# A two-layer attention, MoE and FFN kernel: queries ahead of keys, packed inputs, a ten-step router and a fifth split group

## The chip, the cores and the metric

One Trainium2 chip, eight cores, one program on each. Every core works on one of the eight batch entries and reads all the weights itself; there is no exchange between cores. The time is device microseconds of the slowest core.

## The reference

Per core the input is x [128, 256] (tokens by channels) and a context of the same shape. All is fp32.

```
x = x + attn0(layernorm(x), ctx, mask)   # 16 query heads, 4 key/value heads of 128; q and k rms-normed
x = x + moe(layernorm(x))                # 32 experts of 96, top 8, cut at 0.8 of their sum
x = x + attn1(layernorm(x), ctx)         # 16 heads of 16, int8-like rounding of x, wq, o, wp
x = x + ffn(layernorm(x))                # hidden 1024, ternary weights, rounded inputs

# router of the moe
probs = softmax(x @ gate_weight.T);  top_vals, top_idx = top_k(probs, 8)
renorm = top_vals / sum(top_vals);   cum = cumsum(renorm)
num_keep = min(sum(cum < 0.8) + 1, 8)
rw = top_vals * (arange(8) < num_keep);  rw = rw / sum(rw)
out = sum over experts of (silu(x @ Wg) * (x @ Wu)) @ Wd * weight of the expert

# ffn weights
w_dq = clip(round(w / mean(|w|)), -1, 1) * mean(|w|)
```

## The kernel before

The program is written by engine: each has one queue of instructions, whose order is fixed by hand, and semaphores between them. SyncE (SP) only issues transfers. TensorE does all products, VectorE (DVE) and ScalarE (ACT) copy, scale and normalise, GpSimd (POOL) makes powers and some products of its own. All weights are loaded in advance, in the order of SP's queue.

Start. x, ctx_t, wk0, wq0, cols (biases and norms, 26 columns), wq1, mask, wq2, wq3, wv0, four parts of wo, wkv1, gate_t, wqp, gate_w and val_w (1 MB each, of the FFN), eight groups wm of the MoE (1.125 MB each), out_w and the biases are loaded in this order; ctx_t and the row bk come from ACT's queue. VectorE normalises x (`moments`, `normed`). TensorE runs 11 filler products (`keep_clock(WARM_START)`, line 338, two instructions each, as every fp32 product), transposes xn (`turn`, line 332), adds the row bk to bank SA (line 347), runs another filler, computes the keys on top (line 352), and then the queries of four groups of four heads (`queries(g)`, line 363), between which stand sums of squares, scores, values, `turn_probs`, `attend` and `out_projection`. The keys are squared, summed and scaled in `key_sums` and `scale_keys`, and transposed in `turn_keys`, behind `queries(2)`.

Sizes of the FFN's weights. `sizes(j)` on ScalarE sums the absolutes of gate_w (0), val_w (1), out_w (2), the first two behind `keep_probs(3)`; `weight_sizes` on TensorE adds them over partitions, `gammas` on VectorE inverts them, `raw_wf` scales and rounds on ScalarE, `clipped_wf` and `ternary_wf` finish on VectorE.

MoE. The router is a chain on VectorE (lines 870 to 892), each step behind the one before it (`chained`). 32 experts are done in eight groups g of four. `gate_up(g)` (line 525) is one product of fp32, or for g >= LEAD = 4 three products of fp32r halves (lines 517 to 519): ScalarE writes the high part (`high_gate_up`), VectorE the low one (`low_gate_up`, line 916). `down(g)` is fp32 (line 548), or split likewise for the groups of SPLIT_DOWN (1, 3, 4, 5, 6; lines 556 to 558), with `high_down`, `low_down`, and `keep_hidden`, `low_hidden` (line 926) for the hidden. ScalarE's `silus(g)` and VectorE's `weighed_gate_times_up(g)` (line 901) make h, which TensorE turns (`turn_hidden`). TensorE's order is gate_up(0) to (2), then turn_hidden(g), gate_up(g + 3), down(g).

Behind the MoE stand layer 1's attention and the FFN. Its first steps are a norm on VectorE, `raw_wf(2)` and `diag` (line 1246) on ScalarE.

Of the kernel before, what the change touches and what calls it, by code (L numbers as in the profile page):

```python
# [50 lines left out]
LEAD = 4  # L51
AHEAD = 3
SPLIT_DOWN = (1, 3, 4, 5, 6)
# [3 lines left out]
WARM_START, WARM_KEYS, WARM_QUERY, WARM_MAXIMA, WARM_NORM, WARM_PROBS, WARM_OUT, WARM_HIDDEN = 11, 1, 8, 1, 9, 2, 6, 10  # L57
# [13 lines left out]
x_in ctx_in cols_in mask_in bk_in wk_in wv_in gate_in wkv1_in wqp_in bias1_in wf_in0 wf_in1 wf_in2 out_stored  # L71
# [17 lines left out]
def build(nc, io, out):  # L89
    with ExitStack() as ctx:  # L90
# [13 lines left out]
        x = sb("x", [P, D])  # L104
        ctx_t = sb("ctx_t", [P, KC, S])
        cols = sb("cols", [P, COLS])
        mask = sb("mask", [P, S])
        gate_t = sb("gate_t", [P, KC, NE])
        wkv1 = sb("wkv1", [P, KC, 2 * D])
# [35 lines left out]
        wq = sb("wq", [P, NKV0, KC, GH * HD0])  # L145
# [25 lines left out]
        r_ex = sb("r_ex", [P, NE])  # L171
        r_sum = sb("r_sum", [P, 1])
        r_inv = sb("r_inv", [P, 1])
        top = sb("top", [P, TOPK])
        tsum = sb("tsum", [P, 2])
        tinv = sb("tinv", [P, 2])
        share = sb("share", [P, TOPK])
        cum = sb("cum", [P, TOPK])
        kept = sb("kept", [P, TOPK])
        left = sb("left", [P, TOPK])  # L180
# [41 lines left out]
        r_prob = sb("r_prob", [P, NE + TOPK])  # L222
# [63 lines left out]
        def turned_bank(g):  # L286

            return bank[0] if g >= LEAD and g % 2 == 0 else bank[TURN]

        def down_place(g):  # L290

            if g < LEAD:
                return wdh[:, :], wdl[:, :]
            i, half = divmod(g - LEAD, 2)
            at = slice(half * WDN, (half + 1) * WDN)
            return wgh[:, i, at], wgl[:, i, at]
# [6 lines left out]
        def _(sp):  # L303
            sp.dma_start(x[:, :], io["x"]).then_inc(s["x_in"], 16)
            sp.dma_start(wkv0[:, 0], io["wk0"]).then_inc(s["wk_in"], 16)
            for g in range(NKV0):
                sp.dma_start(wq[:, g], io["wq"][g]).then_inc(wq_in[g], 16)
                if g == 0:
                    sp.dma_start(cols[:, :], io["cols"]).then_inc(s["cols_in"], 16)
                if g == 1:  # L310
                    sp.dma_start(mask[:, :], io["mask"]).then_inc(s["mask_in"], 16)
            sp.dma_start(wkv0[:, 1], io["wv0"]).then_inc(s["wv_in"], 16)
            for g in range(NKV0):
                sp.dma_start(wo[:, heads(g), :], io["wo"][:, heads(g), :]).then_inc(wo_in[g], 16)
            sp.dma_start(wkv1[:, :, :], io["wkv1"]).then_inc(s["wkv1_in"], 16)
            sp.dma_start(gate_t[:, :, :], io["gate_t"]).then_inc(s["gate_in"], 16)
            sp.dma_start(wqp[:, :, :], io["wqp"]).then_inc(s["wqp_in"], 16)
            for j in range(2):
                sp.dma_start(wf[:, j, :], io[("gate_w", "val_w")[j]]).then_inc(s[f"wf_in{j}"], 16)
# [9 lines left out]
        def _(pe):  # L329
# [12 lines left out]
            keep_clock(WARM_START, bank[QA])  # L342
            pe.wait_ge(s["ident"], 2)
            pe.wait_ge(s["xn1"], 1)
            turn(bank[TURN], xn, KC, "x1_turned")
            pe.wait_ge(s["bk_in"], 16)
            nc.tensor.matmul(bank[SA], ones[:, :], bk_row[:, :], start=True, stop=False)
            keep_clock(WARM_KEYS, bank[QA])
            pe.wait_ge(s["ctx_in"], 16)
            pe.wait_ge(s["wk_in"], 16)  # L350
            for c in range(KC):
                last = nc.tensor.matmul(bank[SA], ctx_t[:, c, :], wkv0[:, 0, c, :], start=False, stop=c == KC - 1)
            last.then_inc(s["keys0"], 1)
# [83 lines left out]
            queries(0)  # L437
            queries(1)
# [22 lines left out]
            out_projection(1, 0, GH)  # L461
            attend(3)
            out_projection(2, 0, GH)
            out_projection(3, 0, GH)
            values1()
# [5 lines left out]


# [13 lines left out]
            pe.wait_ge(s["scores_read"], NKV0)  # L486
            weight_sizes(0, 2)
# [4 lines left out]
            pe.wait_ge(s["gate_in"], 16)  # L492
# [36 lines left out]
            def turn_hidden(g):  # L529
# [4 lines left out]
                if g == LEAD:  # L534
                    pe.wait_ge(s["weighed"], LEAD + 2)
                if 1 <= g < LEAD:
                    wait_kept(pe, g - 1)
                if g > LEAD:
                    wait_kept(pe, g - 2)
# [23 lines left out]
            for g in range(NG - AHEAD):  # L563
                turn_hidden(g)
                gate_up(g + AHEAD)
                if g == LEAD:
                    turn_hidden(LEAD + 1)
                down(g)
# [123 lines left out]
        def _(dve):  # L692
# [43 lines left out]
            nc.vector.memset(bk_row[:, :], 0.0).then_inc(s["bk_zeroed"], 1)  # L736
            dve.wait_ge(s["x_in"], 16)
# [3 lines left out]
            dve.wait_ge(s["cols_in"], 16)  # L741
# [26 lines left out]
            def masked_scores(g):  # L768
                dve.wait_ge(s["scores"], g + 1)
                dve.wait_ge(s["q_norm"], g + 1)  # L770
                if g == 0:
                    dve.wait_ge(s["mask_in"], 16)
# [43 lines left out]

            key_sums()
            keep_queries(0)
            scale_keys()
            keep_queries(1)  # L820
# [21 lines left out]
            keep_out(2)  # L842
            keep_out(3)
# [9 lines left out]
            def gammas(n, at):  # L853
                dve.wait_ge(s["gamma_made"], n)
                chained(nc.vector.tensor_scalar(gamma[:, at], bank[SB][:, at], 1.0 / (D * HIDDEN), 1e-5, ALU.mult, ALU.max))
                nc.vector.reciprocal(ginv[:, at], gamma[:, at]).then_inc(s["gamma_ready"], 1)

# [4 lines left out]
            gammas(1, slice(0, 2))  # L862
# [4 lines left out]
            nc.vector.memset(r_prob[:, NE:], -1.0)  # L867
# [3 lines left out]
            nc.vector.tensor_tensor(r_max[:, :], r_max[:, :], rstd[:, 1:2], ALU.mult).then_inc(s["r_max"], 1)  # L871
            dve.wait_ge(s["ex"], 1)
            chained(nc.vector.reciprocal(r_inv[:, :], r_sum[:, :]))
            chained(nc.vector.tensor_scalar(r_prob[:, 0:NE], r_ex[:, :], r_inv[:, 0:1], None, ALU.mult))
            chained(nc.vector.max(top[:, :], r_prob[:, 0:NE]))
            chained(nc.vector.tensor_reduce(tsum[:, 0:1], top[:, :], AX_X, ALU.add))
            chained(nc.vector.tensor_scalar(tsum[:, 0:1], tsum[:, 0:1], 1e-12, None, ALU.max))
            chained(nc.vector.reciprocal(tinv[:, 0:1], tsum[:, 0:1]))
            chained(nc.vector.tensor_scalar(share[:, :], top[:, :], tinv[:, 0:1], None, ALU.mult))
            chained(nc.vector.tensor_tensor_scan(cum[:, :], share[:, :], share[:, :], 0.0, ALU.add, ALU.bypass))  # L880
            nc.vector.tensor_copy(kept[:, 0:1], top[:, 0:1])
            nc.vector.tensor_copy(find[:, 0:1], top[:, 0:1])
            nc.vector.tensor_scalar(left[:, 1:], cum[:, 0:TOPK - 1], THRESHOLD, 1.0, ALU.is_lt, ALU.subtract)
            chained(nc.vector.scalar_tensor_tensor(kept[:, 1:], cum[:, 0:TOPK - 1], THRESHOLD, top[:, 1:], ALU.is_lt, ALU.mult))
            nc.vector.tensor_tensor(find[:, 1:], kept[:, 1:], left[:, 1:], ALU.add)
# [554 lines left out]
```

## Time and profile before

| | us |
|---|---|
| three runs | 107.99, 109.70, 109.74 (median 109.70) |
| the profiled execution | 108.2 |
| its span on the slowest core (core 3) | 106.1 |
| the spans of the cores | 104.8 to 106.1 |
| TensorE busy, of the span | 98.0 |
| VectorE, ScalarE, GpSimd busy | 71.6, 67.6, 26.6 |

A span runs from the first to the last instruction of a core. The engines work side by side, so the busy times don't add up to it.

### The profile page before, as it was taken

The page shows a single profiled execution, that of the slowest core. Times are in us where ns is not written, and L with a number is a line of the kernel's source. Part 1 is how long each engine was busy: PE and PEld are TensorE (multiplying, and loading weights), DVE is VectorE, ACT ScalarE, POOL GpSimd, SP SyncE. Part 2 cuts the span into 40 slices and gives each one's busy share as a digit, 9 for nine tenths or more (in the row PEclk, how much of TensorE's full clock was granted, in tenths as well). Part 3 has the DMA queues.
Part 4 walks back from the last instruction along what each step waited for, and adds up shares of the span by engine and source line. Part 5 has one row for each costly group of instructions (what it writes and reads, how often), then busy time and mean ns, then how long its engine had stood idle before and what let it go on. Part 6 is the DMA issues. An engine that isn't in the chain of part 4 may idle for free.

```text
span 106.1 us, 1802 instructions; the slowest of 8 cores (104.8 to 106.1 us)
## 1 busy us (share of the span) xinstructions
PE 98.0 (92%) x620; PEld 79.8 (75%) x620; DVE 71.6 (67%) x204; ACT 67.6 (64%) x137; POOL 26.6 (25%) x36
## 2 busy tenths in 40 slices
PE   5969999999999999999999999997998899798990
PEld 5944999978876688755679999996785689673860
DVE  2210552694888625388999999989477787781971
ACT  1310244088883991799994948889986995564640
POOL 2030321235735400210000000005027999022000
PEclk9999999999999999999999999999999999999998
DMA  0989999999999999999999988200000000000001
GB/s 8 230 243 301 345 324 363 312 280 288 378 354 311 323 358 357 358 340 316 361 340 344 329 294 278 89 0 0 0 0 6 0 0 3 0 0 6 0 0 49
DMA packets 4330, 20.93 MB, mean 197 GB/s; under 512 B 737, under 2 KB 1249, under 8 KB 2786
## 3 DMA queue, kind: packets, MB, share of 16 engines
q1 hardware_dynamic: 4176, 20.69, 60.0%
q10 hardware_dynamic: 146, 0.13, 0.4%
q8 instruction: 5, 0.08, 0.3%
q14 instruction: 3, 0.02, 0.1%
HBM read 20.69 MB, written 0.13 MB: 196 GB/s over the span
## 4 chain that ended last, share of the span: by engine, by line
PE 73%; DVE 11%; ACT 6%; DMA 6%; issue 2%; DVEq 0%; ACTq 0%
PE psum L525 10%; PE psum L363 7%; PE psum L417 7%; PE psum L332 6%; DMA bk_row<-in_bk 6%; ACT prob L1260 4%; PE psum L410 4%; PE psum L548 4%; PE psum L394 4%; PE psum L383 3%; PE psum L519 3%; PE psum L517 3%; PE psum L518 3%; PE psum L338 2%; PE psum L370 2%
## 5 line engine op out<-in xcount | busy, mean ns | idle before, releaser
L338 PE MATMUL psum<-ones 128*128 128x128 f32 x96 | 14.7, 313 | 1.1 <-DVE ones L735 1.1
L338 PEld LDWEIGHTS psum<-ones 128*128 128x128 f32 x96 | 13.7, 224 | 2.3 <-issue 1.1
L525 PE MATMUL psum<-wm,xn_t 128*128 128x384 f32 x32 | 10.7, 489 | 0.0
L525 PEld LDWEIGHTS psum<-wm,xn_t 128*128 128x128 f32 x32 | 5.9, 190 | 3.7
L1104 ACT ACTIVATE prob<-sc,nmax 128x128 f32<-128x128 f32 x16 | 6.2, 391 | 3.2 <-DVE nmax L783 3.2
L901 DVE SCALAR_TENSOR_TENSOR h<-psum,comb,silu 128x96 f32<-128x96 f32 x32 | 7.9, 310 | 0.3 <-ACT silu L1177 0.2
L363 PEld LDWEIGHTS psum<-xn_t,wq 128*128 128x128 f32 x64 | 7.5, 192 | 0.5 <-issue 0.5
L363 PE MATMUL psum<-xn_t,wq 128*128 128x128 f32 x64 | 7.7, 276 | 0.0
L417 PE MATMUL psum<-wo,o_t 128*128 128x256 f32 x32 | 7.6, 380 | 0.0
L916 DVE TENSOR_TENSOR wgl<-wm,wgh 128x768 fp32r<-128x768 f32 x8 | 7.4, 953 | 0.0
L777 DVE SCALAR_TENSOR_TENSOR sc<-psum,q_norm,mask 128x128 f32<-128x128 f32 x16 | 4.5, 344 | 4.0 <-PE psum L394 4.0
L1177 ACT ACTIVATE silu<-psum,rstd 128x384 f32<-128x384 f32 x8 | 4.6, 581 | 3.4 <-PE psum L519 3.2
L417 PEld LDWEIGHTS psum<-wo,o_t 128*128 128x128 f32 x32 | 5.8, 190 | 1.1 <-issue 0.5
L1330 POOL TENSOR_TENSOR q_norm<-q_eps,neg_half 128x4 f32<-128x4 f32 x4 | 4.0, 1008 | 9.5 <-DVE q_eps L765 9.5
L1365 POOL MEMSET units<- 128x96 f32 x1 | 0.2, 178 | 24.8 <-DVE h L901 24.8
L1193 ACT ACTIVATE wgh<-wm 128x768 fp32r<-128x768 f32 x8 | 6.3, 844 | 0.0
L1205 ACT ACTIVATE wf<-wf,ginv 128x2048 f32<-128x2048 f32 x3 | 6.0, 1999 | 0.0
L517 PE MATMUL psum<-wgh,xh 128*128 128x384 f32 x16 | 5.7, 356 | 0.0
L519 PE MATMUL psum<-wgh,xl 128*128 128x384 f32 x16 | 5.4, 335 | 0.0
L518 PE MATMUL psum<-wgl,xh 128*128 128x384 f32 x16 | 5.4, 335 | 0.0
L1314 POOL TENSOR_TENSOR rstd<-vpe,neg_half 128x1 f32<-128x1 f32 x3 | 1.7, 557 | 13.6 <-DVE vpe L708 8.1
L1260 ACT ACTIVATE prob<-psum,nmax 128x128 f32<-128x128 f32 x16 | 4.4, 396 | 0.9 <-DVE nmax L979 0.9
(256 smaller groups left out, 245.7 us busy)
## 6 DMA issues: line engine op xcount, KB each, us to landing
wm<-in_wm SPq DMA_DIRECT2D x8, 1152.0 KB, 29.9
wq<-in_wq SPq DMA_DIRECT2D x4, 512.0 KB, 8.8
wo<-in_wo SPq DMA_DIRECT2D x4, 512.0 KB, 12.6
bias<-in_bias SPq DMA_DIRECT2D x1, 1408.0 KB, 36.6
wf<-in_gate_w SPq DMA_DIRECT2D x1, 1024.0 KB, 19.2
wf<-in_val_w SPq DMA_DIRECT2D x1, 1024.0 KB, 21.7
wf<-in_out_w SPq DMA_DIRECT2D x1, 1024.0 KB, 35.6
wkv<-in_wk SPq DMA_DIRECT2D x1, 512.0 KB, 6.5
```

What stands on the lines that cost most here:

```text
L332: last = nc.tensor.transpose(to[:, c * P:(c + 1) * P], src[:, c * P:(c + 1) * P], ident[:, :])
L338: nc.tensor.matmul(to[:, 0:P], ones[:, :], ones[:, :], start=True, stop=True)
L363: last = nc.tensor.matmul(q_bank[g % 2][:, r * S:(r + 1) * S], wq[:, g, c, r * HD0:(r + 1) * HD0], xn_t[:, 0, c, :], start=c == 0, stop=c ...
L417: last = nc.tensor.matmul(bank[ACC][:, 0:D], o_t[:, g % 2, r * S:(r + 1) * S], wo[:, h, :], start=h == 0, stop=h == NH0 - 1)
L517: nc.tensor.matmul(to, xh[:, c, :], high, start=c == 0, stop=False)
L518: nc.tensor.matmul(to, xh[:, c, :], low, start=False, stop=False)
L519: last = nc.tensor.matmul(to, xl[:, c, :], high, start=False, stop=c == KC - 1)
L525: last = nc.tensor.matmul(gu_bank[g % 3][half][:, 0:GW], xn_t[:, 1, c, :], wm[:, g, at:at + GW], start=c == 0, stop=c == KC - 1)
L901: last = nc.vector.scalar_tensor_tensor(h0[:, g % 3, at], gu_bank[g % 3][1][:, at], comb[:, g * EG + e:g * EG + e + 1], silu[:, g % 2, at] ...
L916: nc.vector.tensor_tensor(wgl[:, g % 2, at], wm[:, g, at], wgh[:, g % 2, at].bitcast(F32), ALU.subtract).then_inc(s["wgu_lo"], 1)
L1193: nc.scalar.activation(wgh[:, g % 2, at], wm[:, g, at], ACT.Copy).then_inc(s["wgu_hi"], 1)
L1260: last = nc.scalar.activation(prob1[:, h, :], src, ACT.Exp, bias=nmax1[:, h:h + 1])
```

## The change

- The transfers: x, ctx_t and cols become one (`first`); mask goes with wq3, gate_t with wkv1. SP's order is now first, wq0, wk0, wq1, wq2, wq3 and mask, gate_w, wv0, val_w, wkv1 and gate_t, wqp, wo, wm and the rest. ACT issues bk only; its row is zeroed by GpSimd.
- TensorE's start: 6 fillers, the bk row, turn(xn), 2 fillers, queries(0), keys, queries(1). The orders on VectorE and ScalarE follow.
- `sizes(0)` stands behind squares(2), `sizes(1)` in front of keep_probs(3), weight_sizes(0, 2) behind out_projection(1), gammas(1) behind keep_out(2), raw_wf(0) behind k1.
- The router works on the exponentials without dividing by their sum, in ten chained steps; Silu's table is loaded behind the router's exponential; low_x stands in front of the wait for it.
- LEAD is 3: gate_up(3) is split too. down(6) is no longer. The orders on VectorE and ScalarE are written anew.

```diff
-LEAD = 4
+LEAD = 3
 AHEAD = 3
-SPLIT_DOWN = (1, 3, 4, 5, 6)
+PAIRED = 4
+SPLIT_DOWN = (1, 3, 4, 5)
...
-WARM_START, WARM_KEYS, WARM_QUERY, ... = 11, 1, 8, 1, 9, 2, 6, 10
+WARM_START, WARM_FIRST, WARM_QUERY, ... = 6, 2, 8, 1, 9, 2, 6, 10
...
-            sp.dma_start(x[:, :], io["x"]).then_inc(s["x_in"], 16)
+            sp.dma_start(first[:, :], io["first"]).then_inc(s["first_in"], 16)
+            sp.dma_start(wq[:, 0], io["wq"][0]).then_inc(wq_in[0], 16)
             sp.dma_start(wkv0[:, 0], io["wk0"]).then_inc(s["wk_in"], 16)
-            for g in range(NKV0):
+            for g in range(1, NKV0 - 1):
                 sp.dma_start(wq[:, g], io["wq"][g]).then_inc(wq_in[g], 16)
...
+            sp.dma_start(wq_mask[:, (NKV0 - 1) * KC * GH * HD0:], io["wq_mask"]).then_inc(wq_in[NKV0 - 1], 16)
+            sp.dma_start(wf[:, 0, :], io["gate_w"]).then_inc(s["wf_in0"], 16)
             sp.dma_start(wkv0[:, 1], io["wv0"]).then_inc(s["wv_in"], 16)
+            sp.dma_start(wf[:, 1, :], io["val_w"]).then_inc(s["wf_in1"], 16)
+            sp.dma_start(wkv1_gate[:, :], io["wkv1"]).then_inc(s["wkv1_in"], 16)
+            sp.dma_start(wqp[:, :, :], io["wqp"]).then_inc(s["wqp_in"], 16)
             for g in range(NKV0):
                 sp.dma_start(wo[:, heads(g), :], io["wo"][:, heads(g), :]).then_inc(wo_in[g], 16)
...
             keep_clock(WARM_START, bank[QA])
+            pe.wait_ge(s["bk_in"], 16)
+            nc.tensor.matmul(bank[SA], ones[:, :], bk_row[:, :], start=True, stop=False)
             pe.wait_ge(s["ident"], 2)
             pe.wait_ge(s["xn1"], 1)
             turn(bank[TURN], xn, KC, "x1_turned")
...
+            keep_clock(WARM_FIRST, bank[QA])
...
             queries(0)
+            keys()
             queries(1)
...
+            chained(nc.vector.max(top[:, :], r_ex[:, 0:NE]))
+            chained(nc.vector.tensor_tensor_scan(cum[:, 1:], top[:, :], top[:, :], 0.0, ALU.add, ALU.bypass))
+            chained(nc.vector.reciprocal(cum_inv[:, :], cum[:, TOPK:]))
+            chained(nc.vector.tensor_scalar(active[:, :], cum[:, 0:TOPK], cum_inv[:, 0:1], THRESHOLD, ALU.mult, ALU.is_lt))
+            chained(nc.vector.scalar_tensor_tensor(kept[:, :], active[:, :], 1.0, top[:, :], ALU.mult, ALU.mult, accum_out=kept_sum[:, :]))
+            inverse = nc.vector.reciprocal(kept_inv[:, 0:1], kept_sum[:, :])
+            found = nc.vector.scalar_tensor_tensor(find[:, :], active[:, :], 1.0, kept[:, :], ALU.subtract, ALU.add)
...
+            scaled = nc.vector.tensor_tensor(kept_inv[:, 1:2], kept_inv[:, 0:1], rstd[:, 1:2], ALU.mult)
+            others = nc.vector.match_replace(rest[:, :], find[:, :], r_ex[:, :], -2.0)
...
+            chained(nc.vector.tensor_tensor(sel[:, :], rest[:, 0:NE], r_ex[:, 0:NE], ALU.not_equal))
+            chained(nc.vector.scalar_tensor_tensor(comb[:, :], sel[:, :], kept_inv[:, 1:2], r_ex[:, 0:NE], ALU.mult, ALU.mult))
...
+            nc.scalar.activation(seen[:, 1:2], ident[:, 0:1], ACT.Silu)
...
             silus(0)
-            raw_wf(1)
+            high_gate_up(3, 0)
+            high_gate_up(3, 1)
             silus(1)
-            high_gate_up(LEAD, 0)
-            high_gate_up(LEAD, 1)
+            raw_wf(1)
             silus(2)
...
-            high_down(6)
             keep_hidden(6)
             sizes(2)
```

## Rows read from the trace of the kernel before

**Rows 1.** The page: busy us (share), instructions; costliest groups: busy, mean ns.
```profile
PE 98.0 (92%) x620; PEld 79.8 (75%) x620; DVE 71.6 (67%) x204; ACT 67.6 (64%) x137; POOL 26.6 (25%) x36
...
L916 DVE TENSOR_TENSOR wgl<-wm,wgh 128x768 fp32r<-128x768 f32 x8 | 7.4, 953 | 0.0
```

**Rows 2.** The cores: span and mean granted clock.
```profile
core 2: 104.8 us, clock 0.998
core 3: 106.1 us, clock 0.997
```

**Rows 3.** Timeline of core 3, start: start us, us, engine, line, what [idle before].
```profile
1.11 5.06 PE L338 MATMUL psum<-ones 128*128 128x128 f32 x22 [1.11 <-DVE ones L735]
6.66 0.41 PE L332 MATMUL psum<-ident,xn 128*128 128x128 f32 x2 [0.48 <-DVE xn L713]
7.58 1.12 PE L347 MATMUL psum<-bk_row,ones 128*128 128x512 f32 x2 [0.52 <-DMA bk_row<-in_bk]
...
8.77 1.88 PE L352 MATMUL psum<-wkv,ctx_t 128*128 128x512 f32 x4
...
4.50 0.43 DVE L703 BATCH_NORM_STATS2 stats<-x 128x6 f32<-128x256 f32 x1 [2.91 <-DMA x<-in_x]
...
1.63 0.47 ACTq L1076 DMA_DIRECT2D bk_row<-in_bk  x1
...
7.11 0.38 ACT L1085 ACTIVATE xn_t<-psum 128x256 f32<-128x256 f32 x1 [3.48 <-PE psum L332]
```

**Rows 4.** The same view of core 2.
```profile
9.21 2.02 PE L363 MATMUL psum<-xn_t,wq 128*128 128x128 f32 x16 [0.17 <-DMA wq<-in_wq]
```

**Rows 5.** Transfers of core 3: KB, us from issue to landing.
```profile
wkv<-in_wk SPq DMA_DIRECT2D x1, 512.0 KB, 6.5
...
ctx_t<-in_ctx_t ACTq DMA_DIRECT2D x1, 128.0 KB, 3.9
...
wf<-in_gate_w SPq DMA_DIRECT2D x1, 1024.0 KB, 19.2
...
wm<-in_wm SPq DMA_DIRECT2D x1, 1152.0 KB, 39.1
```

**Rows 6.** Timeline of SP: their issues; the last is wm's eighth group.
```profile
1.21 0.42 SPq L305 DMA_DIRECT2D wkv<-in_wk  x1
...
10.73 0.45 SPq L319 DMA_DIRECT2D wf<-in_gate_w  x1
...
21.39 7.22 SPq L321 DMA_DIRECT2D wm<-in_wm  x1
```

**Rows 7.** The chain of waits: start us, us, what.
```profile
10.65 3.57 PE psum L363 x32
...
52.21 2.58 PE psum L525 x8
54.79 1.29 PE psum L548 x6
...
56.59 0.17 PE psum L518
...
58.95 0.12 PE psum L558
...
69.45 0.31 issue
```

**Rows 8.** Timeline of TensorE: the first matmul of down(6).
```profile
73.27 0.39 PE L556 MATMUL psum<-wgh,hh 128*128 128x256 f32 x1 [0.57 <-DVE hl L926]
```

**Rows 9.** Timeline of VectorE: the first weighed product.
```profile
49.05 0.99 DVE L901 SCALAR_TENSOR_TENSOR h<-psum,comb,silu 128x96 f32<-128x96 f32 x4 [0.20 <-ACT silu L1177]
```

**Rows 10.** Timeline of ScalarE: exps(0), sizes(0), diag.
```profile
21.32 0.40 ACT L1104 ACTIVATE prob<-sc,nmax 128x128 f32<-128x128 f32 x1 [2.74 <-DVE nmax L783]
...
35.67 1.92 ACT L1151 ACTIVATE wq<-wf 128x2048 f32<-128x2048 f32 x1
...
78.72 0.40 ACT L1246 ACTIVATE diag<-ident,scale 128x128 f32<-128x128 f32 x1 [0.44 <-DVE scale L731]
```

## What I predict, and from what

> **What bounds the kernel now.** I read five views. The totals of the page come first: TensorE is busy for 98.0 of 106.1 us, in 620 matmuls [rows 1]. The cores' spans show that core 3, the profiled one, is 1.3 us longer than the quickest [rows 2]; what the slowest core does decides. The timeline of its first 11 us is where the two differ [rows 3, 4]. The chain of waits is almost nothing but TensorE from 10.65 us to 69.45 us, with each shape at one pitch, so until then a microsecond taken from in front of its queue is a microsecond of the end, and so is a microsecond of its work [rows 7]. After the MoE (76.2 us) the chain hops between engines and nothing in it is edited, so I take that part (about 30 us) as a constant. The profiled run took 108.2 us for a span of 106.1, so 2.1 us lie around the span. The runs shown are 107.99, 109.70 and 109.74 us; their median is 1.5 us above the profiled run.
>
> **The start.** Before: TensorE's queue holds turn(xn), the bk row, two filler instructions, keys, and then queries. bk_in ends a wait at 7.58 us; behind it stand bk, filler, keys (8.77 to 10.65; 1.72 us without the 0.16 that overlaps what is in front) and queries(0), (1), 3.57 us in the chain up to 14.22, so 1.79 us each [rows 3, 7]. On core 2 the bk row is no wait, and queries(0) wait for wq0 until 9.21 us [rows 4].
>
> After: the first transfer carries x, ctx_t and cols, 275 KB. Now x is in use at 4.50 us and ctx_t lands at 0.80 + 3.9 = 4.7 us, issued together [rows 3, 5]; I take 4.8 us for the packed one (bounds: 4.5, and 5.3 if the other 147 KB go one behind the other at some 250 GB/s). From the start of statistics to xn_t kept is 7.49 - 4.50 = 2.99 us [rows 3], hence xn_t at 7.8. wq0 now stands second, 0.79 MB into the queue, where wk0 stood with x and ctx_t ahead of it (the same bytes); wk0 lands at 1.21 + 6.5 = 7.7 us [rows 5, 6]. queries(0) thus run from 7.85 to 9.64, keys to 11.36, queries(1) to 13.15, against 14.22: **1.07 us gained** on core 3. On the quick cores wq0 is the bound, and queries start at about 7.7 in place of 9.2, with keys (1.72) now behind: 0.2 us lost at worst, which the slowest core's time doesn't see, since they were 1.3 us ahead.
>
> The later K chain is covered. Keys end 0.7 us later (11.36 for 10.65), squares, sums, power and scaling take some 3.4 us, so k_scaled stands at 14.8; turn_keys is behind queries(2) and comes at 15.7. Without that cover the 0.7 us would show.
>
> The added wait: bk_in is now in front of turn(xn), so transposes, copy and queries all queue behind it. Its memset goes from VectorE to GpSimd's head (ident some 0.4 us later, needed only at 6.8: hidden), and ctx_t no longer stands ahead of it on ACT's queue. bk took 5.91 us from issue (1.63) [rows 3], ctx_t 3.9. From an issue at 1.35 this gives 5.2 to 7.3 us. I take 5.2, as what made the row late was most likely ctx_t's rows in its own queue, and they are gone. bk's work (0.97, or double at the lower clock) then ends before xn is ready at 6.8: zero cost. At 7.3 us it costs 7.3 + 0.97 - 6.85 = 1.4 us.
> By the Trainium skill, DMA: Bandwidth & Descriptors, "Queues, rings and completion order", an engine takes the rings it has work for in turn, a packet each, so a lone 2 KB row would not wait for whole weight transfers; by that rule it lands at the early bound and the 1.07 us stand. The 5.91 us of this trace speak rather against it.
>
> **Order of the transfers.** gate_w (1 MB) and val_w move ahead of wkv1, wqp and wo. All bytes up to wm are the same, so wm keeps its times. gate_w lands at 10.73 + 19.2 = 29.9 us, with 7.4 MB in; the last wm at 21.39 + 39.1 = 60.5, with 17.4 MB in [rows 5, 6]: 0.33 MB/us. wo1 takes gate_w's place (7.4 MB in, 29.9 us), wo0 comes 0.5 MB earlier, at 28.4. The first out-projection starts at 29.95 us now, 28.9 after the shift: 0.5 us of slack. gate_w itself is in at about 17.6 us (3.84 MB in); sizes(0), 1.92 + 0.1 us, is queued on ScalarE in front of exps(0), where the engine idles 2.74 us before 21.32 [rows 10]: from 17.7 to 19.8, and exps(0) are due at 20.2. Nothing on the path; were gate_w a microsecond late, exps(0) would be 0.6 us late, and then the whole softmax of group 0. sizes(1) goes in front of keep_probs(3), which TensorE needs 2 us later: nothing.
>
> **Router.** 22 instructions become 12, in ten chained steps, each of about 0.2 us: VectorE is done with the weights some 1.7 us sooner; now its first product starts at 49.05 [rows 9]. Silu's table load moves ahead of gate_up(0)'s end, and raw_wf(0), 2.0 us of ScalarE, goes to a gap before it. None of this is on the path itself: TensorE runs gate_up(0) to (2) in order and without a wait, then turns h(0) for 0.33 us until 52.21 [rows 7], and that is weighed by 50.0 even now [rows 9]. Worth nothing alone; it pays for the fifth split group: low_gate_up(3), 2 x 0.95 us [rows 1], is ready at about 50 us in this trace's time, before 52.21.
>
> **MoE on TensorE.** gate_up(3) goes from 2.58 us in fp32 (8 instructions) to twelve at 0.174 = 2.09: -0.49. down(6) goes from nine at 0.12 = 1.07 to 1.29: +0.22 [rows 7]. VectorE and ScalarE lose low_down(6), of the size of a low gate-up part (0.95 [rows 1]), high_down(6) and low_hidden(6), the last of which TensorE waits for before 73.27 [rows 8]. In 69.45 to 73.27 us it does two split downs (2 x 1.07) and three turns (3 x 0.33), 3.1 of 3.8 us [rows 7, 8]; I take the 0.7 us as gained: after walking the new order through, weighed(7) comes near 71.2 and turn(7) near 71.6, so little new waiting appears. Sum: -0.49 + 0.22 - 0.68 = **-0.95 us**. ScalarE allows hardly more: from sizes(2) to raw_wf(2) it runs as one string up to 78.28, and diag, at 78.72, waits only 0.44 us behind it [rows 10]; the string starts at keep_hidden(6), some 0.5 us earlier than now, so diag comes at 77.8 rather than 78.72. 0.9 us it is.
>
> wm has slack: its last group is in at 60.5, and its high part is needed at about 61.0 after the 1.07 us shift. It is the closest of the eight.
>
> Sum: 108.2 - 1.07 - 0.95 = 106.2 us. The same 2.0 us off the median of the runs shown is 107.7. I name 106.8, between the two, as I can't tell which kind of run will prevail.
>
> **Rivals.**
> A, the bk row (or wq0) late on the slowest core: the start gains nothing, only 0.95 remains, 107.2 us on the profile's scale, 107.8 between. For: cores differ by over 1 us in this landing [rows 3, 4]. Chance 0.18.
> B, slower: TensorE's clock level at the start. The 22 filler instructions run at 0.23 us each, double the 0.11 of the same shape from 10.65 us on (3.57 us for 32), although the granted clock reads 1.00 there: the lower of the two levels by pitch (1.2 GHz against 2.4). They keep it busy until 6.2 us, and the turn at 6.66 already is quick (0.41 for two) [rows 3, 7]. After, 12 fill until about 3.9, then it idles for bk, runs 2, idles for xn. If the level rises only late, bk, turn, filler, queries(0) and keys double: up to 0.44 + 1.79 + 1.72 = 3.9 us more, which gives 108.2 - 2.0 + 3.9 = 110.1, or 110.7 on my scale. It decides from 2.0 us of doubled work on, that is queries(0) in full and a little of keys. For: less filler, more idle time. Against: the gaps are of a microsecond, and gaps of 0.5 us did not matter. Chance 0.12, with half of it (a rise during queries(0), 0.9 us lost) landing near 107.7.
> The Trainium skill, TensorE: Matmul & The Clock Gate, "What's actually happening", has it that the lower level is the default and that activity releases it; it speaks against less filler, and by it the result would be B's. The trace agrees as far as slow filler and quick work behind it go.
> C, MoE doesn't gain: two more low parts of 0.95 us [rows 1] enter VectorE's queue between the products that TensorE turns; or wm7 binds [rows 5, 6]. Only the start's 1.07 remain: 107.1, or 107.7 between. Chance 0.15.
> D, more: all small gaps of the MoE (1.3 us against a plain sum of matmuls, where I took 0.7) and wm landing sooner by fewer small rows: 105.5 us. Chance 0.13.
>
> **How the numbers follow.** Forecast 0.42, A 0.18, B 0.12, C 0.15, D 0.13. Range 104.8 to 109.0: from D against the lowest run shown, to A and C against the median with a part of B. 2% (2.2 us off 109.7, which a measurement of this kernel can just tell from none) is almost exactly my gain: half of the forecast, all of D and a little of A and C make faster 0.42; slower is half of B and of a worse order, 0.10; the rest, 0.48, is no change.
>
> **What would show it.** queries(0) at 7.9 us and before keys; bk's matmuls before 6.8; VectorE's last router step 1.7 us earlier against gate_up(0); no wait of TensorE above 0.3 us between the second and the last down; diag held by raw_wf(2). Wrong if filler and queries show pitch 0.21 after 7 us, if exps(0) or the first out-projection wait for a transfer, or if high_gate_up(7) waits for wm.

## The result, and the profile after

| us | before | after |
|---|---|---|
| four runs each, on one chip | 107.99, 108.19, 109.70, 109.74 | 118.19, 118.53, 118.82, 119.59 |
| median | 108.94 | 118.67 |
| ratio after to before | | 1.103 (95% interval 1.087 to 1.119) |

The changed kernel is slower, by 9.7 us at the median, and the time lies far outside the predicted 104.8 to 109.0. The profiled execution took 119.59 us for a span of 117.6. Its cores, read first (span and mean granted clock of each), already say most of it:

```profile
core 0: 103.7 us, clock 1.000
...
core 2: 116.7 us, clock 0.832
...
core 4: 117.6 us, clock 0.832
...
core 7: 105.4 us, clock 1.000
```

One program ran on eight cores and gave two kinds of spans. Four cores (0, 1, 6, 7) have what the forecast asked for, 103.7 to 105.4 us against 104.8 to 106.1 in the run before ([rows 2] are two of those). Four (2 to 5) are 12 us longer, 115.9 to 117.6, at a mean clock of 0.83. In the other three executions the low cores were 2 and 3; 0 and 1; 0, 1, 4 and 5. They always come as a pair (0-1, 2-3, 4-5, 6-7), and which pair changes from one execution to the next of the same program.

A clock row by stage shows when it happens. Windows of TensorE on core 4, the slowest (window, us, busy and number of matmuls, granted clock, DMA share, GB/s):

```profile
8.00:12.00 4.00, 3.42 (x19) 1.00 1.01 280
12.00:16.00 4.00, 4.00 (x32) 0.83 1.00 341
50.00:60.00 10.00, 10.00 (x32) 0.81 1.00 345
90.00:100.00 10.00, 9.78 (x81) 0.81 0.00 0
```

The same view of core 0, in the same execution:

```profile
12.00:16.00 4.00, 4.00 (x39) 1.00 0.96 299
50.00:60.00 10.00, 9.98 (x62) 1.00 1.00 336
```

And on core 2 the drop itself:

```profile
11.40:11.80 0.40, 0.40 (x6) 1.00 1.11 311
11.80:12.20 0.40, 0.40 (x6) 0.86 1.30 285
12.20:12.60 0.40, 0.40 (x5) 0.81 0.55 138
```

So at about 12 us, in the middle of queries(1), the granted clock falls from 1.00 to 0.81 and stays there to the end. DMA moves as much on either core (345 and 336 GB/s from 50 to 60 us), so slower transfers are not what differs. The page (of core 4) shows the same over all 40 slices, and its totals answer to [rows 1]:

```profile
PE 110.4 (94%) x612; PEld 91.1 (77%) x613; DVE 70.6 (60%) x196; ACT 68.9 (59%) x138; POOL 28.6 (24%) x37
...
PEclk9999888888888888888888888888888888888888
...
L526 PE MATMUL psum<-wm,xn_t 128*128 128x384 f32 x24 | 9.7, 572 | 0.0
L916 DVE TENSOR_TENSOR wgl<-wm,wgh 128x768 fp32r<-128x768 f32 x10 | 9.1, 951 | 0.3 <-ACT wgh L1197 0.2
```

TensorE does 8 matmuls less and takes 12.4 us longer for them. The fp32 product of gate_up needs 572 ns, against 489 on the page of before:

```profile
L525 PE MATMUL psum<-wm,xn_t 128*128 128x384 f32 x32 | 10.7, 489 | 0.0
```

The low gate-up part on VectorE is unchanged, at 951 for 953 ns [rows 1]: TensorE slowed and VectorE did not. In the chain of waits, whose steps carry the pitch without its modelled ends, gate_up(0) to (2) on core 4 are

```profile
49.12 9.55 PE psum L526 x24
```

where an undisturbed core has 7.82 us (below): a factor of 1.22, and 1/0.81 is 1.23. A stretch bound by TensorE pays the whole factor; one that waits for other engines pays less, so that the mean cost of a fallen core is 116.5 - 104.2 = 12.3 us over these four executions, not 0.23 x 92.

Where a kernel below has executions with and without such a fall, its ratio leaves out those with one (and a few that one slower core made over 1.5% longer), while medians and counts are over all.

### The profile page after: what moved, and what is told of

Its sections match the earlier page's. It is cut to its first block, busy times and chain, and to the rows that moved or that the text cites. A ratio compares the mean times of both kernels' runs of the same rounds, so it can differ in the third digit from the quotient of the medians.

```text
span 117.6 us, 1780 instructions; the slowest of 8 cores (103.7 to 117.6 us)
## 1 busy us (share of the span) xinstructions
PE 110.4 (94%) x612; PEld 91.1 (77%) x613; DVE 70.6 (60%) x196; ACT 68.9 (59%) x138; POOL 28.6 (24%) x37
## 4 chain that ended last, share of the span: by engine, by line
PE 84%; DMA 8%; ACT 2%; DVE 1%; SPq 1%; issue 1%; DVEq 0%
PE psum L336 8%; PE psum L526 8%; DMA wq_mask<-in_wq 8%; PE psum L417 7%; PE psum L330 7%; PE psum L363 6%; PE psum L549 5%; PE psum L394 4%; PE psum L410 4%; PE psum L625 4%; PE psum L518 3%; PE psum L520 3%; PE psum L519 3%; PE psum L383 3%; PE psum L615 2%; PE psum L370 2%
## 5 line engine op out<-in xcount | busy, mean ns | idle before, releaser
L363 PE MATMUL psum<-xn_t,wq_mask 128*128 128x128 f32 x64 | 9.0, 301 | 1.2 <-DMA wq_mask<-in_wq 1.2
L363 PEld LDWEIGHTS psum<-xn_t,wq_mask 128*128 128x128 f32 x64 | 8.4, 212 | 2.2 <-DMA wq_mask<-in_wq 1.4
L916 DVE TENSOR_TENSOR wgl<-wm,wgh 128x768 fp32r<-128x768 f32 x10 | 9.1, 951 | 0.3 <-ACT wgh L1197 0.2
L1197 ACT ACTIVATE wgh<-wm 128x768 fp32r<-128x768 f32 x10 | 8.0, 837 | 0.0
L518 PE MATMUL psum<-wgh,xh 128*128 128x384 f32 x20 | 7.8, 392 | 0.0
L776 DVE SCALAR_TENSOR_TENSOR sc<-psum,q_norm,wq_mask 128x128 f32<-128x128 f32 x16 | 4.5, 344 | 5.4 <-PE psum L394 5.4
L519 PE MATMUL psum<-wgl,xh 128*128 128x384 f32 x20 | 7.4, 368 | 0.0
L520 PE MATMUL psum<-wgh,xl 128*128 128x384 f32 x20 | 7.4, 368 | 0.0
L549 PE MATMUL psum<-wm,h_t 128*128 128x256 f32 x24 | 7.1, 440 | 0.0
L759 DVE TENSOR_TENSOR q_t<-psum,first 128x512 f32<-128x512 f32 x4 | 2.8, 690 | 7.1 <-PE psum L363 7.1
```

Source lines behind the costliest of these rows:

```text
L363: last = nc.tensor.matmul(q_bank[g % 2][:, r * S:(r + 1) * S], wq[:, g, c, r * HD0:(r + 1) * HD0], xn_t[:, 0, c, :], start=c == 0, stop=c ...
L518: nc.tensor.matmul(to, xh[:, c, :], high, start=c == 0, stop=False)
L519: nc.tensor.matmul(to, xh[:, c, :], low, start=False, stop=False)
L520: last = nc.tensor.matmul(to, xl[:, c, :], high, start=False, stop=c == KC - 1)
L549: last = nc.tensor.matmul(to, h0_t[:, g % 2, t * P:(t + 1) * P], wm[:, g, at:at + D], start=False, stop=g == NG - 1 and t == GT - 1)
L916: nc.vector.tensor_tensor(wgl[:, g % 2, at], wm[:, g, at], wgh[:, g % 2, at].bitcast(F32), ALU.subtract).then_inc(s["wgu_lo"], 1)
```

## The experiments

Theories of the fall, by the letters that the expectations use. F (filler): with 6 fillers in place of 11 ahead of the first dense work, pairs of cores fall more often. O (order): queries, keys and queries behind each other without a gap bring it. P: it comes from something later in the kernel, or from the packed transfers. L, added after the second set of runs: it comes where dense real work starts within a microsecond of the rise of the clock. In what follows "a fall" is an execution in which a pair of cores has a mean clock below 0.85.

**The first four kernels.** The changed kernel with 11 fillers, with keys first, with the whole old start, and the kernel before with 6.

```diff
-WARM_START, WARM_FIRST, ... = 6, 2, ...       # a_fill11
+WARM_START, WARM_FIRST, ... = 11, 2, ...
...
-            queries(0)                        # a_keys1st: also wk0 ahead of wq0 on SP,
             keys()                            # and key_sums, k_sq ahead of the queries' steps
+            queries(0)
             queries(1)
...
-WARM_START, WARM_KEYS, ... = 11, 1, ...       # b_fill6, in the kernel before
+WARM_START, WARM_KEYS, ... = 6, 1, ...
...
-            pe.wait_ge(s["bk_in"], 16)        # a_oldstart: a_keys1st, 11 and 1 fillers, and
-            nc.tensor.matmul(bank[SA], ones[:, :], bk_row[:, :], start=True, stop=False)
             turn(bank[TURN], xn, KC, "x1_turned")
+            pe.wait_ge(s["bk_in"], 16)        # the bk row behind the turn, as before
+            nc.tensor.matmul(bank[SA], ones[:, :], bk_row[:, :], start=True, stop=False)
```

a_fill11: 

> The changed kernel with 11 fillers at the start instead of 6, nothing else. Theory F (too little filler ahead of the first dense work brings the granted clock down to 0.81 on pairs of cores some 6 us after it rises): clock 1.00 on all cores, 106 to 107 us. Theory O (the dense order queries, keys, queries, without a gap, brings it down): still 0.83 mean clock on some pairs, 118 us. Theory P (it is something in the second half, or the packed transfers): also 118 us.

a_keys1st: 

> The changed kernel with keys ahead of the first queries again, on all engines and in the order of transfers; 6 fillers stay. Theory F: 118 us, some pairs at 0.83. Theory O: clock 1.00, 106 to 107.5 us. Theory P: 118 us.

b_fill6: 

> The kernel before with 6 fillers at the start instead of 11, nothing else. Theory F: some pairs of cores at 0.81 from about 12 us, 118 to 120 us. Theory O and P: clock 1.00 and 108 to 109 us, as before.

a_oldstart: 

> The changed kernel with the start of the one before on TensorE, VectorE and ScalarE: 11 fillers, turn of xn, bk row, 1 filler, keys, queries; packed transfers, router, early sizes and the fifth split group stay. Theories F and O: clock 1.00 on all cores, 106.5 to 107.5 us, as only the gain of 1 us of the MoE is left. Theory P: 0.83 on some pairs, 118 us.

Measured: 113.15, 110.97, 114.19 and 112.91 us, beside a kernel before at 114.46 (112.73 to 114.81). In this set of runs, on chip 8, cores 0 to 3 showed mean clocks of 0.87 to 0.97 in every execution of every kernel, the one before included, and cores 4 to 7 of 0.97 to 1.00. No pair had a mean below 0.85. It is the same level of 0.81, but taken in stretches and given back. Core 0 of a_fill11 (TensorE's windows):

```profile
16.00:28.00 12.00, 12.00 (x81) 0.81 1.00 344
32.00:40.00 8.00, 7.95 (x36) 1.00 0.99 338
44.00:52.00 8.00, 8.00 (x30) 0.81 1.01 343
```

Cores 0 to 3 of that execution went down together at 14 us and came back together at 29 us. TensorE was as busy in the stretch at 1.00 as in those at 0.81. The profiled executions of the three other kernels first went down at 36 to 52 us, and all were back at 1.00 by 72 us. None of this follows theory F: the kernel before took as long with 6 fillers as with 11 (114.19 and 114.46 us), and the changed kernel less with 6 and keys first than with 11 (110.97 and 113.15). No unchanged copy of the changed kernel ran beside them. The set is therefore inconclusive on the fall that lasts, it is left out of the counts below, and all four kernels were run again.

**The same kernel on another chip.** No edit in a_same.

a_same: 

> The changed kernel once more, as the yardstick for the three others of this call. If the level of 0.81 belongs to the kernel and not to one chip, some pairs of cores show a mean clock of about 0.83 here too and the time is 118 us; if it belongs to the chip, the kernel is 2 us quicker than the one before beside it.

a_keys1st_2: 

> Keys ahead of the first queries, 6 fillers, on the chip of the yardstick. Theory O (the dense order brings the clock down): no pair at 0.83. Theory F (the short filler does): as the yardstick.

a_fill11_2: 

> 11 fillers, queries first, on the chip of the yardstick. Theory F: no pair at 0.83. Theory O: as the yardstick.

a_oldstart_2: 

> The whole old start on the three engines, new transfers and new second half, on the chip of the yardstick. Theories F and O: no pair at 0.83, 1 us quicker than the kernel before. Theory P (the second half or the transfers): as the yardstick.

Measured, beside the kernel before at 108.82 us with no fall in 19 executions:

| | falls | median us | ratio without falls |
|---|---|---|---|
| a_same | 4 of 11 | 108.06 | 0.9905 [0.9859, 0.9951] |
| a_keys1st_2 | 2 of 4 | 107.39, 109.95, 118.58, 118.71 | |
| a_fill11_2 | 0 of 4 | 106.98 | 0.9883 [0.9827, 0.9939] |
| a_oldstart_2 | 0 of 10 | 107.92 | 0.9911 [0.9854, 0.9969] |

Two things follow. The changed kernel, without any edit, is *faster* than before by 1% where no pair falls, and takes 117 to 119 us where one does: the 1.103 of the result is one end of a mixture. And with keys first it falls all the same, in 2 of 4, so the order of queries ahead of keys is not needed for a fall: theory O is refuted as the whole cause. 0 of 4 with 11 fillers against 4 of 11 is no difference that these numbers can establish.

**Filler alone, all on one chip.**

```diff
-WARM_START, WARM_FIRST, ... = 6, 2, ...
+WARM_START, WARM_FIRST, ... = 6, 7, ...       # a_first7: the 5 fillers come behind turn(xn)
```

a_same_2: 

> The changed kernel again, yardstick of this call. Of fifteen executions so far eight had one or two pairs of cores at a mean clock of 0.83 to 0.85; the same share is expected here, each about 118 us, the rest 107 us.

b_fill6_2: 

> The kernel before with 6 fillers instead of 11. Theory F (a short filler as such brings the level of 0.81): a good part of the executions near 120 us with a pair at 0.83. Theory L (it is the dense real work starting within a microsecond of the rise of the clock; here keys start at 8.8 us as before): none, 108 to 109 us.

a_fill11_3: 

> The changed kernel with 11 fillers. Theories F and L: no pair at 0.83 in any execution, 107 us, 1.5 to 2% under the kernel before. If a pair falls here, the filler only makes it rarer.

a_first7: 

> The changed kernel with its 6 fillers at the start but 7 instead of 2 between the turn of xn and the queries, which start about 0.6 to 1 us later. Theory L: no pair at 0.83, 107.5 us. Theory F: as the yardstick, pairs at 0.83 in about half of the executions.

| | falls | median us | ratio |
|---|---|---|---|
| before | 9 of 23 | 109.90 | |
| a_same_2 | 8 of 8 | 118.85 | 1.0959 [1.0791, 1.1127] (all fell) |
| b_fill6_2 | 4 of 6 | 121.51 | 1.0204 [1.0052, 1.0355] |
| a_fill11_3 | 3 of 13 | 107.40 | 0.9888 [0.9846, 0.9931] |
| a_first7 | 5 of 12 | 111.77 | 0.995 [0.9868, 1.0031] |

8 of 8 against 3 of 13, side by side, for one constant: five more fillers, 5 x 2 instructions, are worth 11.5 us at the median. If both were independent draws from one chance, a split at least this uneven would come about once in a thousand. a_fill11_3 was expected not to fall at all and did 3 times: filler makes the fall rarer and does not prevent it. The kernel before falls too, on this chip in 9 of 23, so the change made a thing that exists more frequent. The five fillers behind the turn (a_first7) help as well, 5 of 12 against 8 of 8; whether less than ahead of it, 5 of 12 against 3 of 13 cannot tell. Theory L expected no fall there and fails. b_fill6_2 points the same way as F (4 of 6 against 9 of 23), without proof by itself.

More filler also starts the queries later, on average at 7.7 us in a_fill11_3 and 8.1 in a_first7, for 7.3 in a_same_2. No run delays them without filler, so whether the busy engine or the later start makes the fall rarer is open.

b_fill6_2 shows something else besides. Its two executions without a fall took 110.56 and 110.95 us, 2% more than the kernel before. On seven of its eight cores the keys took 2.2 to 3.6 us, against 1.88 on the eighth and in the kernel before [rows 3]. Core 3, with a span of 108.4 us:

```profile
6.85 0.66 PE L332 MATMUL psum<-ident,xn 128*128 128x128 f32 x2 [2.81 <-DVE xn L713]
...
9.53 3.52 PE L352 MATMUL psum<-wkv,ctx_t 128*128 128x512 f32 x4
```

On five of the seven that is the late rise of the clock that rival B described (on the other two the lower level came back behind a quick turn), at the price of some 2 us, in the kernel before. There TensorE idled 1.5 to 2.8 us behind its six fillers; in the changed kernel the bk row fills most of that gap, up to 5 or 6 us.

The fall in a_same_2, core 6, comes at the same time as in the profile after (TensorE's windows):

```profile
11.50:12.00 0.50, 0.50 (x7) 0.95 0.86 309
12.00:12.50 0.50, 0.50 (x6) 0.81 1.35 400
```

**How much filler.** 16 and 3 in place of 6, on a third chip.

a_same_3: 

> The changed kernel, yardstick of this call: as in 16 of its 23 executions so far, most show a pair of cores at 0.83 and some 118.5 us.

a_fill16: 

> The changed kernel with 16 fillers. Theory F, more fillers, rarer falls: no more falls than with 11 (3 of 17 executions so far), most likely none, and 108 us, as the fillers now run until 8 us and hold the first queries back by about a microsecond. Theory L (dense work following at once): falls as with 6.

a_fill3: 

> The changed kernel with 3 fillers. Theory F: falls in nearly all executions; where no pair falls, 108 to 109 us, as the level rises in the queries. A theory by which the fall has nothing to do with the start gives the share of the yardstick.

a_oldstart_3: 

> Old start on the three engines, 11 fillers, new transfers and second half (0 of 10 executions fell so far, on a chip where the changed kernel fell in 4 of 11). Theory F: falls as rarely as the kernel before of this call. If the second half or the transfers matter, more often.

| | falls | median us | ratio without falls |
|---|---|---|---|
| before | 1 of 28 | 108.47 | |
| a_same_3 | 7 of 11 | 118.36 | 0.99 [0.9853, 0.9947] |
| a_fill16 | 0 of 12 | 107.94 | 0.9971 [0.9945, 0.9997] |
| a_fill3 | 6 of 12 | 113.43 | 0.994 [0.9904, 0.9976] |
| a_oldstart_3 | 4 of 7 | 118.64 | 0.9885 [0.9835, 0.9935] |

7 of 11 against 0 of 12 repeats the finding on a chip where before hardly falls, and speaks against L once more, which expected falls with 16 as with 6. Three fillers are no worse than six (6 of 12, where F expected nearly all), so it is not a straight dose. Filler isn't free: a_fill16 starts its queries late, as the timeline of its core 0 shows (start, us, what), and has lost most of the gain:

```profile
1.11 6.58 PE L336 MATMUL psum<-ones 128*128 128x128 f32 x32 [1.11 <-DVE ones L736]
...
9.24 2.05 PE L363 MATMUL psum<-xn_t,wq_mask 128*128 128x128 f32 x16
```

With 11 (a_fill11_2, core 0) the queries start 0.8 us later than on the same core with 6 (6.84, below), and the mean span of a core is 104.3 us either way, for 105.4 with 16 (105.4 to 105.7 before):

```profile
1.11 4.95 PE L336 MATMUL psum<-ones 128*128 128x128 f32 x22 [1.11 <-DVE ones L736]
...
7.61 2.05 PE L363 MATMUL psum<-xn_t,wq_mask 128*128 128x128 f32 x16
```

a_oldstart_3 missed its expectation. It has before's fillers and order ahead of 12 us and fell in 4 of 7, where before fell in 1 of 28 beside it; a split so uneven would come by chance about 3 times in a thousand. So F isn't all of it: on this chip 11 fillers did not hold the fall off in a_oldstart_3, and theory P, which expected that, is not excluded.

**What is left of the old start.** x, ctx_t and cols apart again, on top of a_oldstart; and a middle number of fillers in the changed kernel.

```diff
-            sp.dma_start(first[:, :], io["first"]).then_inc(s["first_in"], 16)      # a_unpacked
+            sp.dma_start(x, io["first"][:, 0:D]).then_inc(s["x_in"], 16)
...
+            sp.dma_start(cols, io["first"][:, D + KC * S:]).then_inc(s["cols_in"], 16)
...
+            act.dma_start(first[:, D:D + KC * S], io["first"][:, D:D + KC * S]).then_inc(s["ctx_in"], 16)
...
-WARM_START, WARM_FIRST, ... = 6, 2, ...                                             # a_fill13
+WARM_START, WARM_FIRST, ... = 13, 2, ...
```

a_unpacked: 

> The old start, with x, ctx_t and cols as three transfers again and the zeroing of the bk row back on VectorE; mask, gate_t and the second half stay as changed. The old start with packed transfers fell to 0.83 in 4 of 7 executions on one chip and 0 of 10 on another, the kernel before beside it in 1 of 28 and 0 of 19. If the packed start (an earlier bk row and ctx_t, so that both cores of a pair begin at the same time) is the cause: falls as rarely as the kernel before beside it. If the second half is: falls as often as the old start with packed transfers. Where nothing falls, 107 to 108 us, 1 us under the kernel before, from the MoE alone.

a_fill13: 

> The changed kernel with 13 fillers, between 11 (3 of 17 executions fell) and 16 (0 of 12, but 107.9 us). Theory F: 0 to 2 falls in 12 executions and 107.0 to 107.5 us in the rest, 1 to 1.5% under the kernel before.

Measured, with before at 110.23 us and 5 falls in 11: a_unpacked 114.68, 3 falls in 6, ratio 0.9945 [0.9892, 0.9999]; a_fill13 108.06, no fall in 6, ratio 0.9843 [0.9792, 0.9894]. On this chip before falls as often as a_unpacked, so the packing is neither cleared nor blamed. a_fill13 ran beside no copy with 6 fillers, and 0 of 6 against before's 5 of 11 proves nothing by itself; its median missed the expected 107.0 to 107.5 us.

**All executions together,** without the first set:

| kernel | fillers ahead of the first product | falls |
|---|---|---|
| after, in four sets of runs | 6 | 23 of 34 |
| changed, keys first | 6 | 2 of 4 |
| changed, 6 and 5 more behind the turn | 6 | 5 of 12 |
| changed, 3 fillers | 3 | 6 of 12 |
| changed, 11 | 11 | 3 of 17 |
| changed, 13 and 16 | 13, 16 | 0 of 18 |
| changed, old start | 11 | 4 of 17 |
| changed, old start, unpacked | 11 | 3 of 6 |
| before, 6 fillers | 6 | 4 of 6 |
| before | 11 | 15 of 85 |

The rows come from different chips, which differ by themselves (before: 0 of 19, 1 of 28, 9 of 23 and 5 of 11), so only kernels that ran side by side compare.

**Shown:** the loss is the fall of the granted clock to 0.81 on pairs of cores. In the changed kernel more filler makes it rarer: 11 for 6 on one chip (8 of 8 to 3 of 13), 16 for 6 on another (7 of 11 to 0 of 12). **Open:** how much of the rise from before to after is the filler's, as the old start with 11 fell 4 times in 7 beside a before at 1 in 28 (the new router, MoE and transfers are still in it, and of these only the transfers begin before 12 us); whether the filler or the later start of the queries counts; what part chips have in it, and what in the chip sets it off.

**The version that beats both** is the changed kernel with 11 to 13 fillers: 106.98 us against 108.82, 107.40 against 109.90, 108.06 against 110.23, each beside the kernel before on its own chip. By the ratios without falls it is 1.1 to 1.6% faster.

## Why the prediction was wrong, point by point

**The step that failed is rival B,** "TensorE's clock level at the start". It had the right place and, as far as the runs above go, the right cause, less filler ahead of the dense work; the mechanism and the price were wrong. I let the level rise late, bounded the loss by the work done until then (3.9 us), and gave it 0.12. On the cores that lost the time it did not rise late. On core 2, a fallen one, the start is (timeline of TensorE, after):

```profile
1.11 2.93 PE L336 MATMUL psum<-ones 128*128 128x128 f32 x12 [1.11 <-DVE ones L736]
...
6.21 0.41 PE L330 MATMUL psum<-ident,xn 128*128 128x128 f32 x2 [0.53 <-DVE xn L714]
...
7.09 2.05 PE L363 MATMUL psum<-xn_t,wq_mask 128*128 128x128 f32 x16
```

The turn and the queries run at the quick pitch from 6.2 us on, as the turn did [rows 3]. The late rise exists, on single cores, such as core 7 of the same execution, whose queries(0) take 3.40 us for 2.05 at a granted clock that reads 1.00; its span is 105.4 us:

```profile
7.71 3.40 PE L363 MATMUL psum<-xn_t,wq_mask 128*128 128x128 f32 x16
```

The lower level can also come back for a while behind quick work. On core 0 of a_same_2 (span 106.2 us, mean clock 0.984) the turn is quick at 7.05 us, behind 1.62 us of idle time, and then (the queries, and TensorE's window):

```profile
7.93 3.39 PE L363 MATMUL psum<-xn_t,wq_mask 128*128 128x128 f32 x16
...
9.00:10.00 1.00, 1.00 (x6) 0.50 1.19 357
```

The late rise and such a return cost these cores some 1.3 us each in queries(0), within the 3.9 that rival B allowed.

What cost the time was a third level, 0.81, after five microseconds of quick work, for the rest of the run: 12.3 us, for which the sum and its rivals had no term. Nothing in the rows I read bounded that: the clocks of [rows 2] were 0.998 and 0.997, and three runs of before don't show what it does in 15 of 85. The error in method is that a cost whose duration I could not see was bounded by the work near the edit, when the resource concerned is one that can hold to the end of the program.

The Trainium skill, TensorE: Matmul & The Clock Gate, "Seeing it yourself", describes a peak-current limit that takes a whole die to 13/16 of the clock once a third core of it runs dense matmuls, and holds it while the load lasts. The level agrees with this trace and the holding too (0.81 from 12 us to the end). The extent does not: pairs of cores fell, 2-3 and 4-5 in one execution, which are half of each die, while all eight ran the same program. In a_fill11 it is the other way round: cores 0 to 3, a whole die, went down together at 14 us, but came back at 29 us with TensorE as busy as before (7.95 of the 8 us from 32 to 40). The measurement decides; that the limit is what acted here is likely and isn't shown.

**The start.** Read on cores that did not fall. In a_same (span 103.4 to 105.3 us, all clocks 1.00) TensorE on core 0 is as forecast or better:

```profile
3.83 2.00 PE L342 MATMUL psum<-bk_row,ones 128*128 128x512 f32 x2
5.71 0.66 PE L330 MATMUL psum<-ident,xn 128*128 128x128 f32 x2
...
6.84 2.05 PE L363 MATMUL psum<-xn_t,wq_mask 128*128 128x128 f32 x16
...
10.45 1.95 PE L363 MATMUL psum<-xn_t,wq_mask 128*128 128x128 f32 x16
12.23 0.95 PE L383 MATMUL psum<-ones,q_sq 128*128 128x1 f32 x8
```

The bk row was in by 3.83 us, below my earliest bound of 5.2: rival A's row was not late. The Trainium skill, DMA: Bandwidth & Descriptors, "Queues, rings and completion order", by which an engine takes the rings it has work for in turn, a packet each, agrees with that: the lone row did not wait for the weights of the other queue. queries(0) began at 6.84 rather than 7.85, the first packed transfer having cost nothing, and queries(1) were done by 12.23 rather than 13.15. But core 6, one of the two slowest (105.3 us each), waited where I had put no wait:

```profile
7.10 2.05 PE L363 MATMUL psum<-xn_t,wq_mask 128*128 128x128 f32 x16
9.33 1.96 PE L352 MATMUL psum<-wkv,first 128*128 128x512 f32 x4 [0.17 <-DMA wkv<-in_wk]
12.34 2.05 PE L363 MATMUL psum<-xn_t,wq_mask 128*128 128x128 f32 x16 [1.06 <-DMA wq_mask<-in_wq]
```

queries(1) stood still 1.06 us for wq1. I had followed wq0 and the bk row to their new places and forgotten that everything behind them, come sooner, needs wq1 sooner, while its bytes come no sooner. Queries(1) end at 14.39, against 14.22 before [rows 7]: on this core the **1.07 us** are nil. That is rival A's outcome, by another transfer. Over all eight cores the first sums of squares, which follow queries(1), begin at 12.79 us on average for 13.32 before: half a microsecond of gain, for the 1.07 of the forecast.

**The MoE** was right in sum and in place on core 6. In the chains, gate_up(0) begins at 44.22 us on core 6 of a_same, and on core 3 of before at

```profile
44.06 2.02 PE psum L525 x6
```

diag, in [rows 10] at 78.72, follows at 77.74 in ScalarE's timeline: **1.14 us** shorter, for 0.95 forecast. The chain of core 6, where diag counts only from the end of the step before it, at 77.83:

```profile
44.22 7.82 PE psum L526 x24
...
52.37 0.17 PE psum L518
...
54.48 1.29 PE psum L549 x6
...
71.11 0.89 ACT wm L1135
...
75.94 1.89 ACT wf L1161
77.83 0.30 ACT diag L1246
```

gate_up(3) takes 52.37 to 54.48, 2.11 us for the 2.09 forecast. From 71 us on the path runs through ScalarE's string, sizes(2) to raw_wf(2), and diag stands behind it, as the prediction said; what TensorE saved beyond that is not seen. Rival D did not come: no execution of a_same or a_same_3 was below 106.67 us.

Rival C is not refuted. Core 7 of the same execution is as long as core 6, at 105.3 us, and by another way. Its queries(1) had no wait, but the first out-projection waited for wo, and ScalarE's high part of the last MoE group for wm, which was due at 60.5 us and landed at 63.4; TensorE then waited for the hidden behind it in ScalarE's queue:

```profile
29.44 1.10 PE L417 MATMUL psum<-wo,o_t 128*128 128x256 f32 x4 [0.84 <-DMA wo<-in_wo]
...
63.41 0.85 ACT L1197 ACTIVATE wgh<-wm 128x768 fp32r<-128x768 f32 x1 [1.71 <-DMA wm<-in_wm]
...
65.28 0.38 PE L557 MATMUL psum<-wdh,hh 128*128 128x256 f32 x1 [0.57 <-DVE hl L926]
```

Both are signs that the prediction had named for being wrong, and the step behind them is "all bytes up to wm are the same, so wm keeps its times", with 0.5 us of slack for wo. From the first sums of squares to the end this core needs 92.7 us, where core 6 needs 91.1 and the cores of before 92.0 to 92.3. One core each of after and a_same_3 shows the same (92.4).

**Router and the early sizes.** On VectorE (a_same, core 6) behind the last router step:

```profile
47.65 0.99 DVE L909 SCALAR_TENSOR_TENSOR h<-psum,comb,silu 128x96 f32<-128x96 f32 x4
48.57 1.81 DVE L916 TENSOR_TENSOR wgl<-wm,wgh 128x768 fp32r<-128x768 f32 x2
```

The first product is at 47.65 for 49.05 [rows 9], and against gate_up(0) 1.56 us sooner, 1.7 forecast; low_gate_up(3) is ready at 50.4, before the turn of h(0) ends at 52.37. sizes(0) on ScalarE, same core:

```profile
18.65 1.90 ACT L1135 ACTIVATE wq_mask<-wf 128x2048 f32<-128x2048 f32 x1
...
21.49 0.40 ACT L1102 ACTIVATE prob<-sc,nmax 128x128 f32<-128x128 f32 x1 [0.84 <-DVE nmax L782]
```

0.84 us of idle time remain ahead of the first exponential, so it fits the gap, as forecast.

**The sum,** in executions without a fall: the mean span of a core is 104.2 us on both chips, for 105.4 to 105.7 before, and the ratios are 0.9905 and 0.99. In a_same the gain on the mean is 1.2 us, 0.5 of it up to the first sums of squares and 0.7 behind them; 2.0 were forecast. My 106.8 stands against 107.3, the mean of the ten executions of a_same and a_same_3 in which no core's clock is below 0.99. That part was right in sign and too large, by half of the start's term and by what late transfers took on one core in eight. It is not what decided the result.

## What to carry to other kernels

Filler ahead of the first dense work is a setting to be measured over many executions, not a cost to be trimmed: here five fillers more or less, 2 us of TensorE at a time when it had nothing else to do, decided on one chip whether 12 us were lost in every execution or in 3 of 13. Before pricing an edit near the start, ask which resource could change level there and hold it, and read clock and span of every core in several executions, since one median of four can be either end of a mixture. When a step is moved earlier, follow the transfers of the steps behind it too; on the two slowest cores here the wait was for one of them.

## What the runs showed of the hardware that was not expected

- A granted clock of 0.81, besides the two levels that the forecast reckoned with. In after, a_same_2 and a_fill3 pairs of cores took it together and held it from about 12 us to the end of a 117 us span. In the four profiled executions of the first set, on chip 8, it came in stretches of some 4 to 16 us between 14 and 72 us, on pairs or on a whole die, and went back to 1.00 each time. A few other executions have a pair at a mean of 0.85 or 0.90 (spans of 109 to 115 us), which a later fall or a return would give; none of those was profiled.
- Where 0.81 holds for what is left, the mean of a fallen core's clock dates the fall, by this estimate: nearly always 0.830 to 0.833 with 6 or 3 fillers, with the old start and in the kernel before (12 us of 117 at 1.00), and 0.834 to 0.836 in a_fill11_3, b_fill6_2 and most of a_first7, which puts it about 2 us later.
- Apart from it, single cores are at a mean of 0.98 in some executions and 2 to 3 us longer, in the kernel before too (107.4 to 108.9 us for 105.5). The three such cores that were profiled (one in a_same_2, two in b_fill6_2) were at 0.50 from about 8 to 11.5 us, the lower of the two levels, though the turn ahead of it had been quick.
- A 2 KB row took 5.91 us to land behind a 128 KB transfer of its queue [rows 3], and 1.9 to 2.9 us with the queue to itself: in a_fill3, where TensorE waited for it on all eight cores, it was issued at 1.34 and in use at 3.27 to 4.26.
